# A macaron block on one core: rows moved to ScalarE, the MLP's first products split in three passes, the middle's norms made per sequence with roots on GpSimd

## The chip, the cores and the metric

The kernel runs on one core of a Trainium2 chip. Five engines work side by side, each on its own queue: TensorE (PE, with its weight loads listed as PEld), VectorE (DVE), ScalarE (ACT), GpSimd (POOL) and SyncE (SP), which issues DMAs. They wait for one another through semaphores. The metric is the device time of one execution in microseconds; the time before is the median of three runs, 1605.23 (1603.79 to 1606.14).

## The reference, cut to what matters

The input is 8 sequences of 512 tokens, 128 wide. Three blocks are chained with residuals, each on a normalised input:

```python
x = x + 0.5 * ffn(layernorm(x))
x = x + attn(layernorm(x))
x = x + 0.5 * ffn(layernorm(x))      # the same weights as the first ffn

# ffn, two layers; each layer:
h = shift_token(x)                   # the upper half of the columns comes from the token before
q, k, v = split(h @ wqkv)            # 8 heads of 64
q, k = l2norm(q) * qs, l2norm(k) * ks, then rotary_xpos
x = x + local_attention(q, k, v) @ wo    # window 64, looks one window back, softmax
h = layernorm(shift_token(x)) * g + b
a, g = split(h @ w1 + b1)            # 341 each
x = x + (a * gelu(g)) @ w2 + b2

# attn: layernorm, linear attention with relu features (16 heads of 8), wo, residual,
# layernorm, gelu MLP of 512, gelu on its output, residual
```

Everything is float32.

## The kernel before

The whole state stays on chip. X holds the residual stream, Y a block's running state; each has one tile of 128 tokens by 128 columns per quarter of a sequence. A block ("first" f=0 and "last" f=1) walks over 16 **units**: 8 sequences of layer 0, then 8 of layer 1. A unit has four **steps** s, one per tile of 128 tokens. The work is pipelined by hand: during unit i the projections, the rotation and the scores of unit i run (`U0`), the end of attention of unit i-1 (`U1`), and the MLP of unit i-2 (`U2`). `pipeline` writes out units 0 and 1, loops over units 2 to 14, and writes out unit 15 and two **drain** units that finish what is left. Every engine has its own `body` with the same skeleton, and its queue is in the order in which that body is written; nothing is scheduled later. So the order in the code and the semaphore waits set everything.

In one step PE makes the three projections of a tile (`product`, line 698: three fp32r passes, high and low parts of input and weight), turns queries and keys (`turn`, L705), makes scores on top of a mask product (L769, L778), turns the probabilities (L712), projects the heads' output (L808) and multiplies probabilities and values (L835). ACT makes the squares (L936), copies tiles out of PSUM and takes the exponentials (L929). DVE multiplies by the rotary tables (L1062, L1065), sums squares (L1098), takes row maxima (L1104), copies probabilities (L1089), adds the projected output into Y (L1131). POOL adds the two rotary halves (L1278) and multiplies by the inverse norms (L1287), which DVE finishes at L1084 and which come for two tiles at a time, in steps 1 and 3. PE's `turn` in step 2 waits for the multiplication that follows the norms of step 1.

The MLP of a unit: its shifted rows come by DMA, DVE takes statistics, POOL the root (L1297, a power of -0.5), ACT the normalised rows `hn` (L966); in step 1 PE transposes them, ACT copies the result `h2T`, and PE makes six products `hidden` (L686), two in step 1 and four in step 2, each one fp32 product with weights that a DMA brings into `w1` for each unit. Gelu is on ACT (L908), the gate on DVE (L1046, `gated`), the second product on PE (L723), the last additions on POOL.

At a block's start the rows of the normalised input are made on DVE from X, sequence by sequence (`rows`, L347), one sequence behind each of the first steps. The **middle** (the attention block) runs between: first a chain on DVE (`ln_chain` and `rsqrt_op`, three Newton steps on a bit trick) makes the means and inverse roots of all 32 tiles at once, for two nested norms; then eight attention steps; a second chain; eight MLP steps; a third chain, whose rows start the last block. PE, ACT and DVE run the middle, POOL rests.

Of the kernel before, what the change touches and what calls it, by code (L numbers as in the profile page):

```python
# [27 lines left out]
P = 128  # L28
# [19 lines left out]
ZEROS, SETS = 8, 3 + 7 * DEPTH  # L48
EARLY_SETS = 3 + 6
# [17 lines left out]
def constants():  # L67
# [21 lines left out]
    mask = np.zeros((P, 2, 2, P), f)  # L89
    mask[:, :, :, :] = np.where(seen, 0.0, MASKED)[:, None, None, :]  # L90
    mask[:, 1, :, :] += np.where(c < WINDOW, MASKED, 0.0)[:, None, :]
# [26 lines left out]
def build(nc, t, out):  # L118
    with ExitStack() as ctx:
# [21 lines left out]
        w1 = sb("w1", [P, 2 * HID])  # L141
        w2 = sb("w2", [P, DEPTH, 3, D])
        ropeL = sb("ropeL", [P, DEPTH, TILES, 2, 2, DH])
        mask = sb("mask", [P, 2, 4 * P], BF16)
# [38 lines left out]
        h2T = sb("h2T", [P, N])  # L183
# [19 lines left out]
        mask32 = tables[:, 4 * TILES * DH:].rearrange("p (a n) -> p a n", a=2)  # L203
# [9 lines left out]
        rstdA = sb("rstdA", [P, SEQS * TILES])  # L213
        rstdB = sb("rstdB", [P, SEQS * TILES])
        tmpA = sb("tmpA", [P, 3, SEQS * TILES])
        aden = sb("aden", [P, TILES, AH])

        nA = sq[:, N:2 * N].rearrange("p (t d) -> p t d", t=TILES)
        n1T = h2T
# [30 lines left out]
        w1_in, w1_ready, g_done, yT_done = sem("w1_in"), sem("w1_ready"), sem("g_done"), sem("yT_done")  # L250
        b2_added, w2_ready, ff_evac = sem("b2_added"), sem("w2_ready"), sem("ff_evac")
        a_ln = sem("a_ln")
# [19 lines left out]
        def pipeline(eng, body, after={}):  # L272
# [7 lines left out]
            with eng.Fori(2, UNITS - 1) as i:  # L280
                body(i, True, True, True)
# [62 lines left out]
        def rows(src, j, rstd, dst, done):  # L344

            for n in range(TILES):
                nc.vector.tensor_scalar(dst(n), tile_of(src, j, n), col_of(meanA, j, n), col_of(rstd, j, n),  # L347
                                        ALU.subtract, ALU.mult).then_inc(done, 1)
# [12 lines left out]
        def mlp_steps(eng, step):  # L361
            step(0, 0, True, True, False)
            step(1, 1, True, True, True)
            with eng.Fori(1, SEQS // 2 - 1) as m:
# [6 lines left out]
        def middle_pe(pe):  # L371
# [6 lines left out]
            def attention(j, cur, nxt, prev):  # L378
                if cur:
                    pe.wait_ge(en1T, j + 1)  # L380
# [45 lines left out]
            def mlp(k, par, cur, nxt, prev):  # L426
                if cur:
                    pe.wait_ge(en2T, k + 1)
                    for c in range(AFC):
                        wait(pe, egelu, AFC * (k - 1) + c + 1)  # L430
                        nc.tensor.matmul(ps[:, 1 + c, :], wa1[:, c * P:(c + 1) * P], n1T[:, :], start=True, stop=True).then_inc(pw1, 1)  # L431
# [19 lines left out]
        def middle_act(act):  # L451
            def rows_out(ready, count, done):

                act.wait_ge(ready, count)
                nc.scalar.activation(n1T[:, :], ps[:, 0, :], ACT.Identity, bias=ab[:, :], scale=ag[:, :]).then_inc(done, 1)

            def attention(j, cur, nxt, prev):
# [8 lines left out]
                if cur:  # L466
                    act.wait_ge(pqT, j + 1)
                    nc.scalar.copy(qpT, ps[:, 4, :]).then_inc(eqT, 1)

            def mlp(k, par, cur, nxt, prev):  # L470
# [6 lines left out]
                if prev:  # L477
                    act.wait_ge(aout, k)
                    nc.scalar.activation(out2, out2, ACT.Gelu).then_inc(eout, 1)

# [5 lines left out]

        def middle_dve(dve):
            seq_of = lambda src, j: src[:, bass.ds(j, 1), :].rearrange("p a n -> p (a n)")

            def attention_in(j):  # L490

                rows(X, j, rstdB, lambda n: nA[:, n, :], an1)

            def attention(j, cur, nxt, prev):
# [24 lines left out]
                if cur:  # L519
# [4 lines left out]
                    rows(X, j, rstdA, lambda n: tile_of(Y, j, n), ay)  # L524
                if prev:
                    dve.wait_ge(aadd, j)
                    row_stats(Y, j - 1)

            def mlp_in(k):
                rows(Y, k, rstdA, lambda n: nA[:, n, :], an2)  # L530

            def finish(k):
# [5 lines left out]
                row_stats(X, k)  # L538

# [12 lines left out]
            ALL = SEQS * TILES  # L552
            st, m, v, ra, rb, d = statsA[:, :, :], meanA[:, :], varA[:, :], rstdA[:, :], rstdB[:, :], tmpA

            dve.wait_ge(astat, STATS0 + ALL)
            ln_chain(dve, achain, CHAIN0, st, m, v, ra, d, 1e-5)
            c = CHAIN0 + CHAIN
            dve.wait_ge(achain, c)
            nc.vector.tensor_tensor(d[:, 0, :], ra, ra, ALU.mult).then_inc(achain, 1)
            dve.wait_ge(achain, c + 1)  # L560
            nc.vector.tensor_tensor(d[:, 0, :], d[:, 0, :], v, ALU.mult).then_inc(achain, 1)
            dve.wait_ge(achain, c + 2)
            nc.vector.tensor_scalar(d[:, 1, :], d[:, 0, :], 1e-6, None, ALU.add).then_inc(achain, 1)
# [819 lines left out]
```

## Time and profile before

| what | value |
|---|---|
| median of three runs | 1605.23 us |
| the profiled execution, its span | 1605.38 us, 1603.5 us |
| PE busy | 1421.4 us, 89% |
| DVE busy | 1151.1 us, 72% |
| ACT busy | 1130.5 us, 70% |
| POOL busy | 955.6 us, 60% |
| first loop (units 2 to 15), about | 125 to 690 us |
| middle, about | 742 to 890 us |
| last block's loop, about | 981 to 1548 us |

The profile's times are counted from the start of the span. A line such as `337.22 1.91 POOL L1287 ... [4.53 <-DVE rn L1084]` reads: at 337.22 us POOL was busy for 1.91 us with the instructions of line 1287; before that it had been idle for 4.53 us, and what ended the wait was DVE's instruction of line 1084. A number behind an x counts instructions that stand in one line. Matmuls overlap, so the distance from one start to the next tells what one costs, and not the busy time of each. In the list of stretches the last columns are the granted TensorE clock (1.00 is full speed), the DMA share and GB/s.

### The profile page before, as it was taken

How to read it: one execution, taken by the hardware profiler on the slowest of the kernel's cores; microseconds unless marked ns; L12 is line 12 of the kernel's file. 1: busy time of each engine (PE TensorE's matmuls, PEld its weight loads, DVE VectorE, ACT ScalarE, POOL GpSimd, SP SyncE). 2: the span in 40 equal slices, each digit the busy share in tenths (PEclk: the TensorE clock that was granted, in tenths of full speed). 3: DMA queues.
4: the chain of work that ended last, by engine and by line, in shares of the span. 5: the costliest groups of instructions: out<-in, count | busy, mean ns of one | idle time of the engine just before them, and what ended most of it. 6: DMA issues, size and time to landing. Idle time of an engine off the chain costs nothing.

```text
span 1603.5 us, 43441 instructions
## 1 busy us (share of the span) xinstructions
PE 1421.4 (89%) x15128; PEld 1100.3 (69%) x15128; DVE 1151.1 (72%) x2384; ACT 1130.5 (70%) x3498; POOL 955.6 (60%) x838
## 2 busy tenths in 40 slices
PE   3679999999999999976879578999999999999996
PEld 2567777777777777754847356777777777777773
DVE  6897777777777777755744698777777777777762
ACT  2558888888888888841234266888888888888872
POOL 3556777777777777740000256777777777777762
PEclk8789999999999999988989789999999999999998
DMA  5110111111111111110000111111111111111111
GB/s 207 24 43 21 45 45 45 44 44 43 45 45 45 45 45 45 40 38 1 0 1 0 29 25 47 46 45 45 45 45 45 45 45 45 45 45 43 37 33 68
DMA packets 94277, 67.46 MB, mean 42 GB/s; under 512 B 73232, under 2 KB 73360, under 8 KB 94096
## 3 DMA queue, kind: packets, MB, share of 16 engines
q1 hardware_dynamic: 93018, 66.47, 16.1%
q8 instruction: 32, 0.52, 0.1%
q10 hardware_dynamic: 1206, 0.29, 0.1%
q14 instruction: 21, 0.17, 0.0%
HBM read 7.34 MB, written 2.10 MB: 6 GB/s over the span
## 4 chain that ended last, share of the span: by engine, by line
PE 35%; DVE 8%; ACT 8%; issue 4%; POOL 1%; DMA 0%; SPq 0%; DVEq 0%; POOLq 0%; ACTq 0%
PE ps L698 6%; PE ps L686 6%; ACT pr L929 5%; PE ps L712 3%; PE ps L723 3%; PE ps L778 3%; PE ps L705 3%; PE ps L835 2%; PE ps L431 2%; PE ps L440 2%; PE ps L808 2%; DVE nmax L1104 2%; DVE Y L347 1%; DVE ss L1098 1%; PE ps L383 1%
## 5 line engine op out<-in xcount | busy, mean ns | idle before, releaser
L1278 POOL TENSOR_TENSOR rot<-t,rot 128x512 f32<-128x512 f32 x256 | 327.6, 1280 | 186.8 <-DVE rot L1065 186.8
L1287 POOL TENSOR_TENSOR rot<-rot,rn 128x1024 f32<-128x1024 f32 x128 | 244.6, 1911 | 289.1 <-DVE rn L1084 282.4
L929 ACT ACTIVATE pr<-ps,nmax 128x128 f32<-128x128 f32 x1024 | 361.7, 378 | 75.4 <-DVE nmax L1104 75.4
L1305 POOL TENSOR_TENSOR pr<-pr,rs 128x512 f32<-128x512 f32 x256 | 261.9, 1044 | 87.0 <-DVE rs L1149 87.0
L1062 DVE TENSOR_TENSOR t<-ps,ropeL 128x512 f32<-128x512 f32 x256 | 175.4, 685 | 78.6 <-ACT sq L936 72.3
L698 PE MATMUL ps<-wqkv_hi,hT_hi 128*128 (+1 forms) x384 | 201.4, 524 | 26.5 <-DVE rot L1065 15.1
L929 ACT ACTIVATION_READ_ACCUMULATOR pr<-ps,nmax 128x1 f32 x1024 | 222.5, 217 | 0.0
L686 PE MATMUL ps<-h2T,w 128*128 128x512 f32 (+1 forms) x384 | 203.7, 632 | 7.2 <-ACT h2T L972 6.6
L1104 DVE TENSOR_REDUCE nmax<-ps 128x8 f32<-128x1024 f32 x128 | 156.3, 1221 | 40.3 <-PE ps L778 36.6
L835 PE MATMUL ps<-pT,Vm 128*64 128x64 f32 x2048 | 138.4, 233 | 47.0 <-DVE pT L1089 43.1
L1065 DVE TENSOR_TENSOR rot<-ps,ropeL 128x512 f32<-128x512 f32 x256 | 174.3, 681 | 0.0
L835 PEld LDWEIGHTS ps<-pT,Vm 128*64 128x64 f32 x2048 | 112.4, 141 | 66.6 <-issue 59.3
L698 PE MATMUL ps<-wqkv_hi,hT_lo 128*128 (+1 forms) x384 | 156.3, 407 | 0.0
L698 PE MATMUL ps<-wqkv_lo,hT_hi 128*128 (+1 forms) x384 | 155.6, 405 | 0.0
L1098 DVE TENSOR_REDUCE ss<-sq 128x16 f32<-128x1024 f32 x128 | 154.8, 1209 | 0.0
L1046 DVE SCALAR_TENSOR_TENSOR yT<-ps,cols,gS 128x512 f32<-128x512 f32 (+1 forms) x96 | 71.4, 746 | 113.1 <-PE ps L686 110.7
L778 PE MATMUL ps<-kT,qT 64*64 64x128 f32 x4096 | 139.7, 274 | 8.9 <-ACT qT L944 8.7
L705 PEld LDWEIGHTS ps<-ids,rot 128*128 128x128 f32 x1024 | 119.7, 143 | 37.7 <-POOL rot L1287 12.2
L712 PE MATMUL ps<-ids,pr 128*128 128x128 f32 x1024 | 144.7, 280 | 0.7 <-POOL pr L1305 0.7
L705 PE MATMUL ps<-ids,rot 128*128 128x128 f32 x1024 | 141.5, 277 | 4.1 <-POOL rot L1287 3.0
L808 PE MATMUL ps<-wo,oT 128*128 (+1 forms) x1024 | 135.4, 275 | 5.6 <-DVE hT_lo L1158 5.6
L712 PEld LDWEIGHTS ps<-ids,pr 128*128 128x128 f32 x1024 | 111.4, 140 | 39.8 <-issue 34.6
(150 smaller groups left out, 2865.2 us busy)
## 6 DMA issues: line engine op xcount, KB each, us to landing
Vm<-Vs SPq DMA_DIRECT2D x224, 128.0 KB, 2.4
w<-w1all SPq DMA_DIRECT2D x32, 341.0 KB, 2.6
yst<-Y SPq DMA_DIRECT2D x32, 128.0 KB
h<-Y SPq DMA_DIRECT2D x30, 128.0 KB
yst<-Y SPq DMA_DIRECT2D x32, 112.0 KB
h<-Y SPq DMA_DIRECT2D x32, 112.0 KB
out<-X SPq DMA_DIRECT2D x8, 256.0 KB, 2.1
Y<-in_wqkv SPq DMA_DIRECT2D x2, 768.0 KB, 7.9
```

The lines of the kernel that those rows point to most:

```text
L686: nc.tensor.matmul(bank[0:rows, :], w1[:, h * HID + off:h * HID + off + rows], h2T[:, :], start=True, stop=True).then_inc(w1_ready, 1)
L698: mm = nc.tensor.matmul((bQ, bK, bV)[n], h[:, s * P:(s + 1) * P], w[:, layer, n * INNER:(n + 1) * INNER].rearrange("p a n -> p (a n)"), st ...
L705: mm = nc.tensor.transpose(bT[n][:, c * P:(c + 1) * P], rot[:, ts, n, c * P:(c + 1) * P], eye[:, :])
L712: mm = nc.tensor.transpose(bT[b][:, n * P:(n + 1) * P], pr[:, tp % 2, 4 * b + n, :], eye[:, :])
L778: mm = nc.tensor.matmul(bS[h][toks, pair * P:(pair + 1) * P], qT[head, pair, toks], kT[head, pair, ts * P + w * WINDOW:ts * P + w * WINDOW ...
L835: mm = nc.tensor.matmul(bT[0][head, pair * P + w * WINDOW:pair * P + (w + 1) * WINDOW], (Vs if w else Vm)[:, tp, pair * P + h * DH:pair * ...
L929: e = nc.scalar.activation(pr[:, ts % 2, b, :], bS[h][:, pair * P:(pair + 1) * P], ACT.Exp, bias=nmax[:, 4 * h + pair:4 * h + pair + 1], a ...
L1062: nc.vector.tensor_tensor(t1[:, n, :, :], bank.rearrange("p (h d) -> p h d", h=HEADS), cosines.unsqueeze(1).to_broadcast([P, HEADS, DH]), ...
L1104: nc.vector.tensor_reduce(nmax[:, :], bS2, AX.X, ALU.max, negate=True).then_inc(nmax_ready, 1)
L1278: nc.gpsimd.tensor_tensor(rot[:, s, n, :], t1[:, n, :, :].rearrange("p h d -> p (h d)"), rot[:, s, n, :], ALU.add).then_inc(added[n], 1)
L1287: nc.gpsimd.tensor_tensor(both, both, rn[:, tn // 2, (tn % 2) * 2 * HEADS:(tn % 2 + 1) * 2 * HEADS] .unsqueeze(2).to_broadcast([P, 2 * HEA ...
L1305: nc.gpsimd.tensor_tensor(p4, p4, rs[:, 4 * b:4 * b + 4].unsqueeze(2).to_broadcast([P, 4, P]), ALU.mult).then_inc(pn_done, 1)
```

## The change

Five things change.

1. **First MLP products.** `h2T` is split into a high part (ACT's cast to fp32r) and a low part (DVE: PSUM minus the high part), and the weights likewise. Each `hidden` product becomes three fp32r passes. ACT's cast stands ahead of the first half of the exponentials of step 1 instead of behind it. DVE's new instruction stands in step 1 behind the probability copies; the addition into Y (`projected`) moves there too, ahead of the rotation of the queries.
2. **Weights.** The DMA of `w1` for every unit goes. Once per layer and block ACT casts the weights and POOL subtracts, and the loop over units is cut in two at the change of layer.
3. **Rows on ACT.** The rows at a block's start, and those that the middle's attention puts into Y, are made by ACT as scale and shift (`scaled_rows`) instead of by DVE.
4. **The middle's norms.** The first chain runs for seven of eight sequences, in the last drain unit of the first block (`entry_norms`); all other norms are made per sequence: DVE aggregates the statistics (`aggregate`), POOL takes the roots (`middle_norms`). The middle's two loops are written out.
5. **Mask.** One copy of 128 columns is kept, and the mask product reads it four times over; its table in HBM is smaller.

```diff
-                    nc.tensor.matmul(bank[0:rows, :], w1[:, h * HID + off:h * HID + off + rows], h2T[:, :],
-                                     start=True, stop=True).then_inc(w1_ready, 1)
+                    cut = slice(h * HID + off, h * HID + off + rows)
+                    nc.tensor.matmul(bank[0:rows, :], w1_hi[:, cut], h2T_hi[:, :], start=True, stop=False)
+                    nc.tensor.matmul(bank[0:rows, :], w1_lo[:, cut], h2T_hi[:, :], start=False, stop=False)
+                    nc.tensor.matmul(bank[0:rows, :], w1_hi[:, cut], h2T_lo[:, :], start=False, stop=True).then_inc(w1_ready, 1)
...
-                                nc.tensor.matmul(bS[h][toks, :], eyeb[head, head], mask[head, 1 if s == 2 and w == 0 else 0, :],
+                                nc.tensor.matmul(bS[h][toks, :], eyeb[head, head], mask[head, 1 if s == 2 and w == 0 else 0, :].unsqueeze(1).to_broadcast([DH, PAIRS, P]),
...
# ACT
+                    if s == 1 and U2:
+                        act.wait_ge(h2T_ready, unit - 1)
+                        nc.scalar.copy(h2T_hi[:, :], bV).then_inc(h2T_evac, 1)
                     if qs:
                         exponentials(0)
-                    if s == 1 and U2:
-                        act.wait_ge(h2T_ready, unit - 1)
-                        nc.scalar.copy(h2T[:, :], bV).then_inc(h2T_evac, 1)
...
+                    if f == 0 and isinstance(i, int) and i == 1:
+                        for j in range(3 + s, 4 + s if s < 3 else SEQS):
+                            first_rows(0, j)
+                    elif f == 1 and isinstance(i, int) and i < 2 and TILES * i + s + 1 < SEQS:
+                        first_rows(1, TILES * i + s + 1)
...
+            def mlp_weights(f, layer):
+                if f == 0 and layer == 0:
+                    act.wait_ge(tables_set, SETS)
+                wait(act, w1_ready, 6 * (UNITS * f + SEQS * layer))
+                nc.scalar.copy(w1_hi[:, :], w1all[:, layer, :]).then_inc(w1_hi_set, 1)
...
+        def scaled_rows(act, j, done):
+            for n in range(TILES):
+                nc.scalar.activation(tile_of(Y, j, n), tile_of(X, j, n), ACT.Identity, bias=col_of(shiftA, j, n),
+                                     scale=col_of(rstdA, j, n)).then_inc(done, 1)
...
# DVE
+                    if s == 1 and U2:
+                        dve.wait_ge(h2T_evac, unit - 1)
+                        nc.vector.tensor_tensor(h2T_lo[:, :], bV, h2T_hi[:, :].bitcast(F32), ALU.subtract).then_inc(h2T_done, 1)
+                    if s == 1 and U1 and U2:
+                        projected()
...
                     if s == 0 and drain == 1:
-                        residuals(f, 4, SEQS - 1)
+                        residuals(dve, f, 4, SEQS - 1)
+                        if f == 0:
+                            entry_norms(dve)
...
+        def aggregate(dve, j, count):
+            dve.wait_ge(astat, count)
             for n in range(TILES):
+                nc.vector.bn_aggr(mvA[:, j * TILES + n, :], statsA[:, j * TILES + n, :]).then_inc(moments, 1)
...
# POOL
+                for kind, seqs in ((0, range(SEQS - 1, SEQS)), (1, range(SEQS)), (2, range(SEQS))):
+                    for j in seqs:
+                        ...
+                        pool.wait_ge(moments, TILES * ((0 if kind == 0 else SEQS * (kind - 1) + j + 1) + 1))
+                        k = step(v, mvA[:, cols4, 1], (epsilon, tiny, epsilon)[kind][:, :], ALU.add)
+                        k = step(ra, v, minus_half[:, :], ALU.pow, k)
+                        if kind != 1:
+                            n = step(sh, mvA[:, cols4, 0], minus_one[:, :], ALU.mult)
+                            n = step(sh, sh, ra, ALU.mult, n)
...
# SP
-                        sp.dma_start(w1[:, :], w1all[:, bass.ds(layer, 1), :]).then_inc(w1_in, 16)
...
# the pipeline, and the middle's loops
-            with eng.Fori(2, UNITS - 1) as i:
+            with eng.Fori(2, SEQS + 2) as i:
+                body(i, True, True, True)
+            after.get(SEQS + 1, nothing)()
+            with eng.Fori(SEQS + 2, UNITS - 1) as i:
                 body(i, True, True, True)
...
-            with eng.Fori(1, SEQS - 1) as j:
+            for j in range(1, SEQS - 1):
                 step(j, True, True, True)
```

In the loop, DVE's queue in step 1 before, from the second probability copy to the inverse norms (`rtmp`, `rn`); `t` and `rot` are the queries' rotation, Y the projected output:

```order
L1089 COPY pT<-ps 128x512 [waits pT_ready1]
L1062 ISA [waits added0,sq_done0]
L1062 TENSOR_TENSOR t<-ps,ropeL 128x512
L1065 ISA
L1065 TENSOR_TENSOR rot<-ps,ropeL 128x512
L1131 ISA [waits wo_ready]
L1131 TENSOR_TENSOR Y<-ps,Y 128x128
L1079 ISA
L1080 TENSOR_TENSOR rtmp<-rn 128x32 [waits root_done]
```

The same place in the changed kernel:

```order
L1175 COPY pT<-ps 128x512 [waits pT_ready1]
L1205 TENSOR_TENSOR h2T_lo<-ps,h2T_hi 128x512 [waits h2T_evac]
L1180 ISA [waits wo_ready]
L1180 TENSOR_TENSOR Y<-ps,Y 128x128
L1148 ISA [waits added0,sq_done0]
L1148 TENSOR_TENSOR t<-ps,ropeL 128x512
L1151 ISA
L1151 TENSOR_TENSOR rot<-ps,ropeL 128x512
L1165 ISA
L1166 TENSOR_TENSOR rtmp<-rn 128x32 [waits root_done]
```

One 128x512 instruction is new ahead of the rotation, the addition into Y stands ahead of the rotation instead of behind it, and the inverse norms stand behind all of them in both.

At the end of the first block, DVE's queue in the last drain unit before: the last statistics of X, then the three gates of the last unit (`yT`), then the residual of the last sequence:

```order
L342 BN_STATS statsA<-X 128x6 [waits ax1]
L342 BN_STATS statsA<-X 128x6 x3
L1046 SCALAR_TENSOR_TENSOR yT<-ps,cols,gS 128x512 [waits g_done,w1_ready] x2
L1046 SCALAR_TENSOR_TENSOR yT<-ps,cols,gS 85x512 [waits g_done,w1_ready]
L1165 SCALAR_TENSOR_TENSOR X<-Y,X 128x512 [waits y_final]
```

There now, from the end of the chain for seven sequences (34 instructions of 28 columns stand ahead of `h2T_lo`) to the middle's first rows (`sq`):

```order
L112 SCALAR_TENSOR_TENSOR tmpA<-tmpA 128x28 [waits achain]
L114 SCALAR_TENSOR_TENSOR rstdB<-tmpA,rstdB 128x28 [waits achain]
L375 TENSOR_TENSOR rstdB<-rstdB,rstdA 128x28 [waits achain]
L376 SCALAR_TENSOR_TENSOR shiftA<-meanA,rstdA 128x28
L1205 TENSOR_TENSOR h2T_lo<-ps,h2T_hi 128x512 [waits achain,shiftA_set,h2T_evac]
L1132 SCALAR_TENSOR_TENSOR yT<-ps,cols,gS 128x512 [waits g_done,w1_ready] x2
L1132 SCALAR_TENSOR_TENSOR yT<-ps,cols,gS 85x512 [waits g_done,w1_ready]
L390 TENSOR_SCALAR sq<-X,meanA,rstdB 128x128 [waits norms0]
```

The chain moved from behind the residual of the last sequence to ahead of the last unit's low part, and the middle's first rows follow the gates directly.

## Rows read from the trace of the kernel before

**Rows 1.** Stretches: length, busy us (xinstructions) of PE, PEld, DVE, ACT, POOL; clock

```profile
125.00:690.00 565.00, 548.34 (x6265) 424.95 (x6263) 417.10 (x798) 470.38 (x1496) 412.36 (x365) 1.00 0.18 44
...
744.40:812.00 67.60, 58.11 (x404) 52.50 (x404) 47.54 (x157) 17.91 (x31) 0.00 (x0) 0.98 0.00 0
```

**Rows 2.** Chain of waits, one loop unit: start us, us, engine tile line

```profile
1117.56 1.22 DVE nmax L1104
```

**Rows 3.** Timeline, PE, one loop unit: start us, us, engine line op out<-in

```profile
339.21 0.63 PE L705 MATMUL ps<-ids,rot 128*128 128x128 f32 x4
339.72 1.13 PE L686 MATMUL ps<-h2T,w 128*128 128x512 f32 x2
340.68 0.60 PE L705 MATMUL ps<-ids,rot 128*128 128x128 f32 x4
341.04 0.48 PE L698 MATMUL ps<-wqkv_hi,hT_hi 128*128 x1
341.36 0.40 PE L698 MATMUL ps<-wqkv_lo,hT_hi 128*128 x1
341.59 0.40 PE L698 MATMUL ps<-wqkv_hi,hT_lo 128*128 x1
341.98 1.09 PE L686 MATMUL ps<-h2T,w 128*85 128x512 f32 x2
343.00 0.41 PE L769 MATMUL ps<-mask,eyeb 64*64 64x512 bf16 x4
```

**Rows 4.** The timeline, weight loads of PE, same unit

```profile
339.17 0.42 PEld L705 LDWEIGHTS ps<-ids,rot 128*128 128x128 f32 x4 [0.24 <-POOL rot L1287]
```

**Rows 5.** The timeline, DVE, same unit

```profile
333.78 1.27 DVE L1089 COPY pT<-ps 128x512 f32<-128x512 f32 x2
...
334.97 0.68 DVE L1062 TENSOR_TENSOR t<-ps,ropeL 128x512 f32<-128x512 f32 x1
...
336.80 0.19 DVE L1084 SCALAR_TENSOR_TENSOR rn<-rtmp,rn 128x32 f32<-128x32 f32 x1
```

**Rows 6.** The timeline, POOL, same unit

```profile
328.17 1.02 POOL L1297 TENSOR_TENSOR rstd<-var,minus_half 128x4 f32<-128x4 f32 x1
...
337.22 1.91 POOL L1287 TENSOR_TENSOR rot<-rot,rn 128x1024 f32<-128x1024 f32 x1 [4.53 <-DVE rn L1084]
```

**Rows 7.** Stretches, L347's instructions alone: length, DVE busy (xinstructions), clock

```profile
66.60:125.00 58.40, 22.26 (x24) 0.88 0.16 39
...
901.30:981.10 79.80, 26.20 (x28) 0.84 0.12 28
```

**Rows 8.** The timeline, ACT, end of the first block

```profile
715.78 1.65 ACT L966 ACTIVATE hn<-h,shift,rstd 128x128 f32<-128x128 f32 x4 [4.74 <-POOL shift L1299]
```

**Rows 9.** The timeline, end of the first block and entry of the middle

```profile
712.43 0.38 DVE L1127 BATCH_NORM_AGGREGATE mv<-stats 128x2 f32<-128x6 f32 x4 [0.16 <-DVEq L1125]
...
714.51 2.41 DVE L342 BATCH_NORM_STATS2 statsA<-X 128x6 f32<-128x128 f32 x12
...
719.33 7.57 PE L686 MATMUL ps<-h2T,w 128*128 128x512 f32 x12 [0.68 <-ACT h2T L972]
...
727.74 2.75 PEld L723 LDWEIGHTS ps<-w,yT 128*128 128x128 f32 x24 [1.70 <-DVE yT L1046]
...
734.37 0.21 DVE L293 TENSOR_TENSOR tmpA<-statsA 128x32 f32<-128x32 f32 x1
...
741.23 1.11 DVE L347 TENSOR_SCALAR sq<-X,meanA,rstdB 128x128 f32<-128x128 f32 x4
...
742.40 1.12 PE L375 MATMUL ps<-ids,sq 128*128 128x128 f32 x4 [11.71 <-DVE sq L347]
```

**Rows 10.** The timeline, between the middle's halves and behind the middle

```profile
820.39 1.12 PE L375 MATMUL ps<-ids,sq 128*128 128x128 f32 x4 [6.35 <-DVE sq L347]
...
889.05 0.22 DVE L293 TENSOR_TENSOR tmpA<-statsA 128x32 f32<-128x32 f32 x1
...
901.26 0.79 PE L698 MATMUL ps<-wqkv_hi,hT_hi 128*128 128x512 f32 x1 [1.40 <-DVE hT_lo L1158]
```

More of the change, by code:

```diff
@@ L88, in constants @@
     seen = (a <= c) & (c <= a + WINDOW)
-    mask = np.zeros((P, 2, 2, P), f)
-    mask[:, :, :, :] = np.where(seen, 0.0, MASKED)[:, None, None, :]
-    mask[:, 1, :, :] += np.where(c < WINDOW, MASKED, 0.0)[:, None, :]
+    mask = np.zeros((P, 2, P), f)
+    mask[:, :, :] = np.where(seen, 0.0, MASKED)[:, None, :]
+    mask[:, 1, :] += np.where(c < WINDOW, MASKED, 0.0)
     hm = np.arange(P) // ADH
@@ L363, in mlp_steps @@
             step(1, 1, True, True, True)
-            with eng.Fori(1, SEQS // 2 - 1) as m:
+            for m in range(1, SEQS // 2 - 1):
                 step(2 * m, 0, True, True, True)
@@ L490, in attention_in @@
             def attention_in(j):
-                rows(X, j, rstdB, lambda n: nA[:, n, :], an1)
+                dve.wait_ge(norms[0], j + 1)
+                mean = (lambda n: col_of(meanA, j, n)) if j < SEQS - 1 else (lambda n: mvA[:, j * TILES + n, 0:1])
+                rows(X, j, mean, rstdB, lambda n: nA[:, n, :], an1)
             def attention(j, cur, nxt, prev):
@@ L622, in body @@
                             sp.dma_start(Vm[0:WINDOW, s, :], Vs[WINDOW:P, s - 1, :]).then_inc(vm_in[s], 16)
-                    if s == 3 and U1:
-                        wait(sp, w1_ready, 6 * (UNITS * f + i - 1))
-                        layer = (i - 1) // SEQS
-                        sp.dma_start(w1[:, :], w1all[:, bass.ds(layer, 1), :]).then_inc(w1_in, 16)
             def i_next(i, f):
@@ L640, in _ @@
             load(wqkv_in[:, 0, :], t["wqkv"][:, 0, :], first_in)
-            load(tables, t["tables"], tables_in)
+            load(tables[:, 0:4 * TILES * DH + 2 * P], t["tables"], tables_in)
             load(vecs[:, :], t["vecs"].partition_broadcast(P), tables_in)
@@ L1249, in _ @@
             dve.wait_ge(tables_in, 16 * TABLES)
-            for half in range(2):
-                nc.vector.tensor_copy(mask[:, :, half * 2 * P:(half + 1) * 2 * P], mask32).then_inc(tables_set, 1)
+            nc.vector.tensor_copy(mask[:, :, :], mask32).then_inc(tables_set, 1)
             rope_tables(0)
@@ L1330, in after_first, with middle_norms, step @@
                 pool.wait_ge(tables_set, SETS)
+            def middle_norms():
+                done = [0]
+                def step(out, a, b, op, after=None):
+                    if after is not None:
+                        pool.wait_ge(pool_norm, after)
+                    nc.gpsimd.tensor_tensor(out, a, b, op).then_inc(pool_norm, 1)
+                    done[0] += 1
+                    return done[0]
+                for kind, seqs in ((0, range(SEQS - 1, SEQS)), (1, range(SEQS)), (2, range(SEQS))):
+                    for j in seqs:
+                        cols4 = slice(j * TILES, (j + 1) * TILES)
+                        v, ra, rb, sh = varA[:, cols4], rstdA[:, cols4], rstdB[:, cols4], shiftA[:, cols4]
+                        d = tmpA[:, 0, cols4]
+                        pool.wait_ge(moments, TILES * ((0 if kind == 0 else SEQS * (kind - 1) + j + 1) + 1))
[4 more added lines that the diff above has]
+                            n = step(sh, sh, ra, ALU.mult, n)
+                        if kind == 0:
+                            k = step(d, ra, ra, ALU.mult)
+                            k = step(d, d, mvA[:, cols4, 1], ALU.mult, k)
+                            k = step(d, d, tiny[:, :], ALU.add, k)
+                            k = step(rb, d, minus_half[:, :], ALU.pow, k)
+                            k = step(rb, rb, ra, ALU.mult, k)
+                        pool.wait_ge(pool_norm, done[0])
+                        pool.sem_inc(norms[kind], 1)
             split(0)
```

185 lines of the change are left out of this document (113 added, 72 removed).

## The prediction

> **What bounds the kernel now.** I read the busy time by stretch first, then the chain of waits through one unit of the loop, then the timelines of PE, DVE and POOL around the place where that chain leaves PE, and last the timeline of the block ends and of the middle. The stretch of the first loop shows PE busy nearly all the time at full clock [rows 1]: 548 of 565 us. A reader could stop there and call PE the bound, so that whatever PE saves is gained. The chain says less: in each unit it runs along PE from the second step round to the probabilities of step 0, then through ACT's exponentials and DVE's row maximum [rows 2], and only from there back to the MLP's first products. So a unit is a ring of two arcs, one of ACT, DVE and POOL, one of PE, and it shrinks only by what is taken from an arc.
>
> The seam between them is the turning of the queries' and keys' tile at the start of step 2. PE starts it at 339.21, the moment its previous products end [rows 3], yet its weight load had waited 0.24 us for POOL's multiplication by the inverse norms [rows 4]. That multiplication began 0.2 us after DVE finished the norms (336.80 + 0.19 against 337.22), took 1.91, and POOL had been idle 4.53 us before it [rows 6]. Both arcs thus arrive at the seam within a few hundredths. What is late on either side shows at once, what is early on one side alone is lost.
>
> Outside the loops the kernel is bound differently. At both block starts DVE's normalised rows take 0.93 us each [rows 7], against 0.28 for the same work where POOL rests (four in 1.11) [rows 9]. In the middle PE stands 11.71 us at the entry and 6.35 us between the halves, waiting for chains of tiny DVE instructions [rows 9, 10].
>
> **The change, part by part, against the profiled execution of 1605.4 us (span 1603.5 and 1.9 around it; the median of the runs, 1605.2, is the same within 0.2).**
>
> *The first MLP products.* An fp32 product costs PE 0.96 behind a transpose (339.72 to 340.68) and 1.02 with its wait for the next (341.98 to 343.00). Three passes of the kind that the projections already use cost 0.32 for the first behind a transpose and 0.23 for each other, 0.78 in all (341.04, 341.36, 341.59) [rows 3]. Four of a unit's six products stand behind the seam: one gains 0.18, one 0.24, two about 0.1, so that PE's arc is 0.6 shorter. The two ahead of it gain some 0.35 in time that ends in the wait for POOL.
>
> The third pass needs a rest part. DVE makes it in step 1, behind the two probability copies and ahead of Y and the queries' rotation; everything behind it moves by one such instruction. Two copies take from 333.78 to 334.97, 0.60 each [rows 5]; DVE's inverse norms, POOL's multiplication and PE's turning each come 0.6 later. That the addition into Y goes ahead of the rotation changes nothing for the norms, which stand behind both. ACT's cast now stands ahead of four exponentials, so these and the roots behind them come at most one 512-wide operation, 0.6, later; DVE arrives for the roots 0.6 later itself, so nothing is added. Sum: +0.6 on one arc, -0.6 on the other, nothing per unit. The bounds are -0.95 (PE's whole saving is gained) and +0.6 (PE's arc gives nothing back); I take 0 because the row nearest to the decision, the weight load that waits for POOL, says that there is no slack. Over 28 full units: 0, between -27 and +17.
>
> *Weights held on chip.* One transfer per unit goes; no engine waited for it, so nothing. Instead ACT casts and POOL subtracts the weights once per layer, four times. ACT's cast, 682 wide, lies between 0.6 (a 512-wide operation) and 1.65 (four 128-wide ones, [rows 8]); POOL's subtraction, by 1.91 for 1024 columns [rows 6], is 1.3. From nothing to 2 each; I take 0.7: +3.
>
> *Rows on ACT.* In the first start six sets of four rows leave DVE, 22.26 us, and in the second seven sets, 26.20 [rows 7]. They stood between one step's end and the next step's rotation, so they are on the path. ACT takes 1.65 for four such instructions [rows 8], and also in front of the squares that the rotation waits for. First start: 22.3 - 6 x 1.65 = 12.4 gained. Second: 26.2 - 7 x 1.65 = 14.6, less 3.6 since three of the sets stand in a unit where PE still waits for POOL: 11 gained. Bounds: nothing (the next engine is as late) and the full 22 and 26.
>
> *Entry of the middle.* The chain for seven sequences now runs in the drain, on DVE: from the last statistics' end (714.51 + 2.41 = 716.92), 33 instructions as before (734.37 to 741.23, 6.86) and a 34th: to 723.9. But the rest part of the last unit is queued behind it. The products that began at 719.33 begin at 724.7, 5.4 later; their 7.57 becomes some 6.9 (six products, 0.1 each); gating and second product end 3.8 after that (726.90 to 727.74, then 2.94), at 735.4 instead of 730.7. There the transposes of the middle follow at once, instead of at 742.40 [rows 9]. Gain 7, of which the chain would have given 12 if nothing had stood behind it.
>
> *Between the halves* 18 of the 33 instructions go, 3.7, and four aggregations come, 0.4 [rows 9]: 3.3 gained of the 6.35 us stop [rows 10]. *Behind the middle* the products of the second block need only the last sequence's statistics, its aggregation and a rest part (889.05 + 0.4 + 0.7, with the wake-ups 890.3) instead of chain, rows and transfer until 901.26 [rows 10]: 11 gained, since the first sequence's rows and transfer lie under the MLP's last steps.
>
> *POOL's roots.* A power costs 1.02 [rows 6], the other small operations 0.2 by my estimate, so 22 us for eight sequences twice. POOL did nothing in the middle, DVE was busy 47.5 of 67.6 us in the attention [rows 1]. The Trainium skill (SBUF — State Buffer, section "SBUF: two separate sides") has VectorE and GpSimd share one port pair as an exclusive lock: the later one stands still for the other's whole instruction. The block starts bear it out, where a row costs 0.93 instead of 0.28. By that rule all 22 us could land on DVE, 20 of them in its idle time; without it, none would. I take +1.
>
> The smaller mask and tables shorten loads ahead of the first product; nothing counted.
>
> Sum: 0 + 3 - 12.4 - 11 - 7 - 3.3 - 11 + 1 = -40.7, so **1565 us**.
>
> **The rivals.**
> *A, the loop keeps PE's saving.* If POOL's multiplication has more slack than the one load shows, or DVE's other waits shrink as PE comes earlier, a unit falls by up to 0.95: 28 x 0.95 = 27, 1538. For it: PE's share of the stretch. Against: the wait for POOL in the row at the seam.
> *B, the inserted instruction is not paid back.* If PE's arc does not shorten (the third product waits for DVE's gate, and each pass pays 0.32 as behind a transpose, 0.96 for three), the units grow by 0.6: +17, 1582. For it: the 0.16 us that PE waited before the product at 341.98 (341.82 by the passes' spacing).
> *C, the starts gain nothing*, since ACT's rows stand in the same serial place and its own exponentials bind: 1565 + 23 = 1588. Against: 1.65 is under half of what DVE paid.
> *D, slower than before.* The mask products now read one row four times over instead of a stored 512-wide one. Place: four steps of 28 units, 112 times, ahead of the scores on PE. It decides from 40.7 / 112 = 0.36 us a step; at half a microsecond the time is 1565 + 56 = 1621. Nothing in the trace shows such a read on PE; against it, DVE's rotation reads a repeated operand at 0.60 start to start, no more than a plain copy [rows 5].
>
> **How the numbers follow.** Forecast 0.52 (own range 1553 to 1577: 12 either way, half of what the starts give), A 0.24, B 0.14, C 0.04, D 0.04; 0.02 for a change that comes out even. The range takes in most of A and all of B: 1536 to 1586. A measurement of this kernel tells about 0.2%, 3 us, from no change. Above it ends D, and 0.01 of C for B and C together with dearer weights: slower 0.05, same 0.02, faster 0.93.
>
> **What would show it.** In the changed profile a loop unit should still take about 40.4 us (565 over 14 units, [rows 1]), with PE standing about a microsecond for POOL at the turning in step 2 and the three-pass products at 0.70 to 0.78. DVE's small chain should stand in the drain with the rest part of the hidden input right behind it, PE idle there until about 5 us later than now. The stops at the entry and behind the middle should be gone. The block starts should show four rows on ACT ahead of the squares, and none on DVE. A unit of 39.5 proves A, one of 41 B; mask products that take longer than 0.41 prove D. The forecast is wrong if the starts do not shrink by about 20 us together or if the unit moves by more than 0.4.

## The result and the profile after

The changed kernel takes 1554.4 us (median of 4 runs, 1553.9 to 1556.5) against 1605.5 for the kernel before in the same session: ratio 0.969, 95% interval 0.967 to 0.970, so 3.1% faster. The forecast was 1565 with a range of 1536 to 1586. The profiled execution has a span of 1554.7 us against 1603.5. The page of after begins like this:

```profile
span 1554.7 us, 43007 instructions
PE 1376.0 (89%) x15320; PEld 1124.0 (72%) x15320; DVE 1105.5 (71%) x2362; ACT 1158.7 (75%) x3590; POOL 986.8 (63%) x899
```

PE is busy for the same share of a shorter span. Where the 48.8 us went is read from marks on PE that both kernels have: the transposes of the hidden input (one set per unit), the middle's first transposes, the MLP's first product, the second block's first product, the end.

| stretch, from mark to mark | before | after | difference | forecast |
|---|---|---|---|---|
| start to the first hidden transposes | 131.9 | 127.2 | -4.7 | -12.4 |
| first loop, 13 units | 525.3 | 520.2 | -5.1 | 0, and half of +3 |
| drain and entry of the middle | 85.3 | 78.7 | -6.5 | -7 |
| attention and the stop between the halves | 80.0 | 73.6 | -6.4 | -3.3 + 1 |
| MLP of the middle to the second block's first product | 78.9 | 67.4 | -11.5 | -11 |
| from there to its first hidden transposes | 95.2 | 86.7 | -8.5 | -11 |
| second loop, 13 units | 527.6 | 520.2 | -7.5 | 0, and half of +3 |
| last unit, drain and end | 79.5 | 80.7 | +1.3 | 0 |

The medians differ by 51 us, where the forecast had 40.7. That it lies no further off is luck, since the errors offset each other: the starts gave 13.2 instead of 23.4, but the loops gave 12.5 where the forecast had +3, and the stretch with the stop between the halves gave 6.4 instead of 2.3.

The seam of the loop, which [rows 3] showed before, on PE's timeline of after (start, duration, line, operation; in brackets the idle time ahead and what ended it):

```profile
293.88 0.66 PE L759 MATMUL ps<-ids,rot 128*128 128x128 f32 x4 [0.94 <-POOL rot L1357]
294.29 0.48 PE L739 MATMUL ps<-h2T_hi,w_hi 128*128 128x512 f32 x1
294.61 0.40 PE L740 MATMUL ps<-h2T_hi,w_lo 128*128 128x512 f32 x1
294.84 0.40 PE L741 MATMUL ps<-h2T_lo,w_hi 128*128 128x512 f32 x1
295.07 0.60 PE L759 MATMUL ps<-ids,rot 128*128 128x128 f32 x4
...
296.21 0.44 PE L739 MATMUL ps<-h2T_hi,w_hi 128*85 128x512 f32 x1
...
297.05 0.41 PE L823 MATMUL ps<-mask,eyeb 64*64 64x512 bf16 x4
```

PE stands 0.94 us for POOL, as foretold. A product of three passes takes 0.78 (294.29 to 295.07) and 0.84 up to the mask product. The mask product, which now reads one row four times over, still takes 0.41: rival D is out.

What ends that wait is seen one step earlier, on DVE and then POOL, in the same unit of after; these rows answer to [rows 5, 6]:

```profile
285.63 1.21 DVE L1161 TENSOR_SCALAR ss<-ss 128x32 f32<-128x32 f32 x1
286.76 1.21 DVE L1195 TENSOR_REDUCE nmax<-ps 128x8 f32<-128x1024 f32 x1
287.89 1.27 DVE L1175 COPY pT<-ps 128x512 f32<-128x512 f32 x2
289.09 0.68 DVE L1205 TENSOR_TENSOR h2T_lo<-ps,h2T_hi 128x512 fp32r<-128x512 f32 x1
...
291.51 0.19 DVE L1170 SCALAR_TENSOR_TENSOR rn<-rtmp,rn 128x32 f32<-128x32 f32 x1
```

```profile
285.53 1.27 POOL L1348 TENSOR_TENSOR rot<-t,rot 128x512 f32<-128x512 f32 x1
291.92 1.90 POOL L1357 TENSOR_TENSOR rot<-rot,rn 128x1024 f32<-128x1024 f32 x1 [5.13 <-DVE rn L1170]
```

From the row maximum (286.76) to the inverse norms DVE has no gap, and POOL's multiplication begins 0.2 us behind them. And ahead of the row maximum stands the row that the prediction overlooked: an instruction on 32 columns (it bounds the sums of squares) that takes 1.21 us. POOL began an addition of 1.27 us just 0.10 us ahead of it. In the second layer's units DVE comes first, and there it takes 0.18 (DVE's row, then POOL's, of such a unit of after):

```profile
486.11 0.18 DVE L1161 TENSOR_SCALAR ss<-ss 128x32 f32<-128x32 f32 x1
```

```profile
486.13 1.29 POOL L1348 TENSOR_TENSOR rot<-t,rot 128x512 f32<-128x512 f32 x1
```

The kernel before has the slow form, 1.21 to 1.32, in 27 of its 28 full units (its DVE, then its POOL):

```profile
331.51 1.21 DVE L1075 TENSOR_SCALAR ss<-ss 128x32 f32<-128x32 f32 x1
332.64 1.21 DVE L1104 TENSOR_REDUCE nmax<-ps 128x8 f32<-128x1024 f32 x1
```

```profile
331.42 1.27 POOL L1278 TENSOR_TENSOR rot<-t,rot 128x512 f32<-128x512 f32 x1
```

This is the exclusive lock that the prediction cited from the Trainium skill (SBUF — State Buffer, section "SBUF: two separate sides") and weighed only for the middle. The trace agrees with it here: 0.18 or 1.21 for the same instruction, by which engine began first.

### The profile page after: what moved, and what is told of

Same layout as the page of the kernel before. It is cut to its first block and busy times, and to the rows that moved or that the text cites. A ratio compares the mean times of both kernels' runs of the same rounds, so it can differ in the third digit from the quotient of the medians.

```text
span 1554.7 us, 43007 instructions
## 1 busy us (share of the span) xinstructions
PE 1376.0 (89%) x15320; PEld 1124.0 (72%) x15320; DVE 1105.5 (71%) x2362; ACT 1158.7 (75%) x3590; POOL 986.8 (63%) x899
## 5 line engine op out<-in xcount | busy, mean ns | idle before, releaser
L752 PE MATMUL ps<-wqkv_hi,hT_hi 128*128 (+1 forms) x384 | 176.0, 458 | 27.3 <-DVE rot L1151 13.6
L889 PE MATMUL ps<-pT,Vm 128*64 128x64 f32 x2048 | 133.5, 228 | 17.8 <-DVE pT L1175 13.3
L832 PEld LDWEIGHTS ps<-kT,qT 64*64 64x64 f32 x4096 | 115.7, 133 | 41.2 <-issue 35.8
L889 PEld LDWEIGHTS ps<-pT,Vm 128*64 128x64 f32 x2048 | 108.3, 137 | 36.9 <-issue 29.7
```

What stands on the lines that cost most here:

```text
L752: mm = nc.tensor.matmul((bQ, bK, bV)[n], h[:, s * P:(s + 1) * P], w[:, layer, n * INNER:(n + 1) * INNER].rearrange("p a n -> p (a n)"), st ...
L832: mm = nc.tensor.matmul(bS[h][toks, pair * P:(pair + 1) * P], qT[head, pair, toks], kT[head, pair, ts * P + w * WINDOW:ts * P + w * WINDOW ...
L889: mm = nc.tensor.matmul(bT[0][head, pair * P + w * WINDOW:pair * P + (w + 1) * WINDOW], (Vs if w else Vm)[:, tp, pair * P + h * DH:pair * ...
```

## The experiments

Most are edits of the changed kernel (1554.4 us); one is an edit of the kernel before. Times are medians, ratios are against the kernel before, and the cuts of code are shortened.

**What the three passes give.** One fp32 product again in place of each three:

```
-  matmul(bank, w1_hi, h2T_hi); matmul(bank, w1_lo, h2T_hi); matmul(bank, w1_hi, h2T_lo)
+  matmul(bank, w1_hi, h2T_hi)      # w1_hi and h2T_hi kept in fp32
```

> The changed kernel with the first MLP products put back to one fp32 product each; the casts, the rest part on DVE and every wait stay. Theory (two arcs in series, and PE's arc alone gives the loop's gain): the arc of PE from the turning in step 2 to the output product of step 0 grows from 32.8 back to about 33.75 us, the unit from 40.1 (first layer) and 39.85 (second) by 0.9, the wait for POOL at the turning shrinks from 0.95 to about 0.5 because the two products ahead of it grow too, and 28 units and two drains make about 26 us: 1580. Rival (the loop's gain comes from something else, such as the different times of one DVE instruction in the two layers): units within 0.15 us of 40.1 and 39.85, time 1553 to 1558.

Measured: 1575.7 (ratio 0.981, 0.979 to 0.982), 21 us more than the changed kernel. PE at the turning of this run:

```profile
334.81 0.65 PE L757 MATMUL ps<-ids,rot 128*128 128x128 f32 x4 [0.62 <-POOL rot L1355]
335.30 1.02 PE L739 MATMUL ps<-h2T_hi,w_hi 128*128 128x512 f32 x2
336.16 0.60 PE L757 MATMUL ps<-ids,rot 128*128 128x128 f32 x4
...
337.29 1.07 PE L739 MATMUL ps<-h2T_hi,w_hi 128*85 128x512 f32 x2
338.29 0.41 PE L821 MATMUL ps<-mask,eyeb 64*64 64x512 bf16 x4
```

In the first layer the unit grows from 40.1 to 40.8. From the turning to step 0's output product PE takes 33.50 us instead of 32.81, and the output product to the turning stays at 7.29. So the passes are worth 0.7 us per unit there. (In the second layer they are worth 0.5, 33.38 against 32.87; most of its units grow by 0.3 more since the slow instruction of 32 columns stands there too in this run.) The fp32 product also slows its neighbours: the transposes ahead of it occupy 0.49 (334.81 to 335.30), with three passes 0.41. The kernel before took 33.77. The other 0.27 lie in the first 4 us behind the seam: its product at 341.98 began 0.16 late, and the one at 339.72 took 0.96 [rows 3] where the same product takes 0.86 here (335.30 to 336.16). These are short waits, gone probably because PE now arrives later there than the engines it waited for. The theory's 0.9 was too high.

**The slow instruction ahead of the row maximum.** In the changed kernel, in all units:

```
-  if s % 2 and U0: bounded_sums()          # ahead of the row maximum
+  if s == 1 and U0: bounded_sums()         # behind it (step 3 stays)
```

> The changed kernel with one DVE instruction of step 1, the bounding of the sums of squares (128x32), put behind the row maximum instead of ahead of it. Theory (that instruction takes 1.21 us instead of 0.18 when POOL's addition has begun just before it, in the first-layer units; in the second-layer units it slips in ahead): it takes 0.18 in all units, the row maximum begins 0.9 earlier, and the first-layer units fall from 40.1 to the second layer's 39.84 or a little below, no further since the hidden input's cast is next: 15 units by 0.26, 4 us, about 1550. Rival (the two layers differ by something else): first-layer units stay at 40.1, time 1554 within 1.

Measured: 1553.6 (ratio 0.966 to 0.969): the time is the rival's, the units move as in the theory. The first layer's units fall from 40.10 to 39.94, and the time from output product to turning is now 6.96 in both layers; but the first start grew by 2.1 us, probably since the roots now wait behind the row maximum there too, and that ate up what the loops gained. The row maximum was freed, but the next thing on DVE waits for ACT's copy of the hidden input. The same move in the kernel before, in the units with an MLP alone:

> The kernel before with the bounding of the sums of squares in step 1 put behind the row maximum, in the units that carry an MLP. Theory (there too it takes 1.21 us instead of 0.18, but PE came to the turning just when POOL had finished, so that an earlier POOL gives nothing at the seam, at most the 0.2 us of PE's small waits behind it): unit 40.3 to 40.5, 1600 to 1605. Rival (the lock was on the path of the kernel before, as the row maximum stands behind it on DVE): the unit falls by 0.5 to 0.9, 1580 to 1592.

Measured: 1578.6 (ratio 0.984, 0.983 to 0.986): 25 us from one moved line. The theory fell and the rival held, with a gain a little beyond its range. DVE and POOL of that run:

```profile
327.59 1.23 DVE L1104 TENSOR_REDUCE nmax<-ps 128x8 f32<-128x1024 f32 x1 [0.23 <-PE ps L778]
328.73 0.17 DVE L1075 TENSOR_SCALAR ss<-ss 128x32 f32<-128x32 f32 x1
```

```profile
327.31 1.27 POOL L1280 TENSOR_TENSOR rot<-t,rot 128x512 f32<-128x512 f32 x1
```

The row maximum began 0.28 us into POOL's addition and took its usual 1.23, so the addition does not hold it up; the instruction on 32 columns now comes behind the addition and takes 0.17. The first loop's unit is 39.54 instead of 40.47, and output product to turning 5.85 instead of 6.73, still with no wait of PE. The trace of the kernel before held the same answer: in its first full unit the instruction took 0.49 (at 129.81), output product to turning 5.84 and the unit 39.56. PE's own way to the turning hangs on the row maximum too: its products of probabilities and values wait for the copies behind it (0.62 at 375.09 in the kernel before), its MLP products for ACT's copy behind the exponentials (0.21 at 376.50). Both waits are gone in this run. Two arcs that meet within hundredths met because one instruction drove both.

**The hidden input ahead of the output product.** The bounding moved (units with an MLP), and PE's four transposes of the hidden input put ahead of the output product:

```
-  wo product; transposes of hn        +  transposes of hn; wo product
```

> The changed kernel with two moves in step 1 of the units that carry an MLP: the bounding of the sums of squares behind the row maximum (as in the run that moved it in all units), and on PE the transposes of the hidden input ahead of the output product instead of behind it. Theory (with the bounding out of the way the rest part waits 0.5 us for ACT's copy of the hidden input, and that for PE's transposes, which stand behind 0.9 us of output product): the time from the output product to the turning in step 2 falls by 0.5 us, the wait for POOL there from 0.95 to about 0.45, the unit from 39.9 to about 39.4: 28 units by 0.6 against the changed kernel, 1538. Rival (POOL's arc is bounded by ACT's roots or the copies, not by the hidden input): unit stays at 39.9, 1552.

Measured: 1531.6 (ratio 0.954 to 0.957), 23 us less than the changed kernel; the unit is 39.3. The theory had 39.4, but its wait was wrong: PE still stands 0.86 to 0.89 for POOL in most units, because PE's own chain moved up as well.

```profile
326.44 0.66 PE L759 MATMUL ps<-ids,rot 128*128 128x128 f32 x4 [0.89 <-POOL rot L1359]
```

**Rows of the starts.** Back on DVE:

> The changed kernel with the normalised rows of the two block starts back on DVE, where they stood before; everything else as changed. The prediction's term (-12.4 and -11 for the rows on ACT): 1554 + 23 = 1577. Theory after the comparison (the steps of the two starts shrank by 6.5 and 7.3 us only, since ACT's rows stand in front of the squares that the copies of queries and keys wait for): 1554 + 14 = 1568. Rival (the starts gained from the other edits and the rows on ACT are worth nothing): 1554 to 1557.

Measured: 1570.0 (ratio 0.976 to 0.979), 15.6 us more, near the theory and below the prediction's term; by the marks 8.9 in the first start and 8.1 in the second. The rows on ACT are worth two thirds of the forecast's 23. Then the same rows left on ACT but moved within their step, from behind the copy of the attention output to behind the copy of the values and the roots:

> The changed kernel with ACT's four-row sets of the two starts moved inside their step: behind the copy of the values and the roots instead of behind the copy of the attention output at the step's end. Theory (each set of 1.66 us stands in front of the next step's squares, and the scores wait for the copies behind these; in the middle of the step ACT waits 1.8 to 2.1 us for the probabilities and the row maximum): 12 sets leave the path in part, the two starts shrink by 8 to 18 us together, 1536 to 1546. Rival (the steps of the starts are set by DVE and POOL, and ACT's waits of 1.5 to 2 us at the copies of the queries only follow them): within 3 us of 1554.

Measured: 1544.0 (ratio 0.961 to 0.964), 10.4 us less than the changed kernel. A set of rows and the scores in step 3 of the second block's second unit of the changed kernel, then the scores here:

```profile
929.35 1.70 ACT L546 ACTIVATE Y<-X,shiftA,rstdA 128x128 f32<-128x128 f32 x4
933.42 1.10 PE L832 MATMUL ps<-kT,qT 64*64 64x128 f32 x32 [1.68 <-ACT qT L1009]
```

```profile
923.83 1.07 PE L832 MATMUL ps<-kT,qT 64*64 64x128 f32 x32
```

A set takes 1.65 to 1.70 us on ACT, as read from [rows 8]. In front of the squares and of the copies behind them, the scores wait 1.68; in ACT's idle time PE waits for nothing of it.

**The very start.** A wait added to POOL, for the first rows to be done:

```
+  pool.wait_ge(y_final, 1)
   split(0)
```

> The changed kernel with one wait added on POOL: the first split of the weights begins only when DVE has finished the first sequence's rows. Theory (at the very start POOL's 3.46 us subtraction holds DVE's four rows up, 4.21 us instead of 1.11, because the shorter table load lets it begin before them): the rows take 1.1 again, the first transposes stand at about 14.4 us instead of 17.3, everything behind comes 2.8 us earlier: about 1551.5. Rival (the first transposes are late because of the transfers into the staging tile): rows short, transposes still near 17, time unchanged at 1554.

DVE and POOL in the changed kernel, then in this run:

```profile
7.63 4.21 DVE L336 TENSOR_SCALAR Y<-X,mean,rstd 128x128 f32<-128x128 f32 x4
```

```profile
7.80 3.46 POOL L1395 TENSOR_TENSOR wqkv_lo<-Y,wqkv_hi 128x1536 fp32r<-128x1536 f32 x1 [7.35 <-ACT wqkv_hi L1095]
```

```profile
7.70 1.11 DVE L336 TENSOR_SCALAR Y<-X,mean,rstd 128x128 f32<-128x128 f32 x4
```

```profile
9.60 3.42 POOL L1395 TENSOR_TENSOR wqkv_lo<-Y,wqkv_hi 128x1536 fp32r<-128x1536 f32 x1 [9.15 <-ACT wqkv_hi L1095]
```

The first transposes stand at 14.27 instead of 17.31, but the edit is not what did it. ACT's copy of the weights, which POOL waits for in any case, ended later than the rows here because the weights landed later. They landed early in four of the ten profiled executions of the changed kernel and its edits, and the first transposes then stand at 17.3 to 17.6; in the other six, of which three lack this wait, at 14.2 to 14.4. The lock is seen, the wait's worth isn't; and of the 3.0 us only 0.9 were left at the first hidden transposes. One run of 1554.4 against 1554.4 decides nothing.

**The drain.** DVE's chain of 34 behind the rest part:

> The changed kernel with DVE's chain of 34 small instructions for the middle's entry put behind the rest part of the last hidden input instead of ahead of it. Theory (in the drain PE stands 6.71 us because the rest part is queued behind the chain): the first products of the drain begin at the time of the copy of the hidden input, some 5 us earlier; the chain then delays the gating, so that about 3 to 4 us of it are left at the middle's first products: 1550.5. Rival (what the drain gains comes back whole as a wait for the chain at the entry): 1554 within 1.

One run of 1551.5. By the marks 3.0 less at the middle's first transposes, of which 0.5 lie ahead of the edit's place, between the last unit and the first drain unit, where most runs without this edit are as short; 2.1 are left at the second block's first product. PE in the changed kernel:

```profile
715.53 0.77 PE L739 MATMUL ps<-h2T_hi,w_hi 128*128 128x512 f32 x1 [6.71 <-DVE h2T_lo L1205]
...
723.38 2.94 PE L777 MATMUL ps<-w,yT 128*128 128x128 f32 x24 [0.94 <-DVE yT L1132]
726.16 0.60 PE L418 MATMUL ps<-ids,sq 128*128 128x128 f32 x4
```

And with the chain behind it:

```profile
709.27 0.77 PE L739 MATMUL ps<-h2T_hi,w_hi 128*128 128x512 f32 x1 [1.49 <-DVE h2T_lo L1205]
...
718.18 4.57 PE L777 MATMUL ps<-w,yT 128*128 128x128 f32 x24 [1.86 <-DVE yT L1132]
722.59 0.60 PE L418 MATMUL ps<-ids,sq 128*128 128x128 f32 x4
```

The products begin 2.6 us behind the transposes of the hidden input instead of 7.8, so 5.2 sooner, but the second product waits 0.9 longer for the gating, which now stands behind the chain, and it takes 4.57 instead of 2.94 (last section).

**All together**, and the next step: behind the rest part the inverse norms on DVE, and ACT's roots ahead of the exponentials.

> The changed kernel with the edits of four runs together: the first split of the weights behind the first rows, the bounding behind the row maximum and the hidden input's transposes ahead of the output product (units with an MLP), ACT's rows inside the steps of the starts, the entry chain behind the rest part. Theory (the edits stand in different stretches, so their gains add: 23 in the loops, 10 in the starts, 3 in the drain, and 1 to 2 of the very start): 1516 to 1519. Rival (the gains overlap, for instance since the loops' gain stood partly in the starts): 1522 to 1530.

Measured: 1514.9 (ratio 0.942 to 0.946), 39.5 us less than the changed kernel where the single runs gave 36: the gains add.

```
-  rest part; Y; turned(0); inverse_norms    +  rest part; inverse_norms; Y; turned(0)
-  exponentials(0); roots(0)                 +  roots(0); exponentials(0)
```

> As the run with all edits, and in step 1 the inverse norms stand on DVE behind the rest part, ahead of Y and the queries' rotation, with ACT's roots for them ahead of the first four exponentials instead of behind these. Theory (after the earlier edits PE still waits 0.87 us at the turning in step 2 for POOL's multiplication, which needs the inverse norms and nothing of the rotation that stands ahead of them on DVE; it then starts 1.5 us earlier, and PE comes last at the seam): the wait goes to 0 to 0.1, the unit from 39.25 to about 38.4, 28 units by 0.85: 24 us less than the run with all edits, about 1493. Rival (the roots delay the exponentials by 0.5 us and the rotation comes 0.6 later, and one of these sets the next step): half of it or less is left, 1503 to 1516.

Measured: **1503.7** (ratio 0.937, 0.935 to 0.938), 11 us less, not 24: the rival. The unit falls only from 39.3 to 39.0. PE no longer waits at the turning, but right behind it:

```profile
315.57 0.60 PE L759 MATMUL ps<-ids,rot 128*128 128x128 f32 x4
316.63 0.49 PE L739 MATMUL ps<-h2T_hi,w_hi 128*128 128x512 f32 x1 [0.46 <-ACT gS L973]
```

ACT's Gelu, which has to read out the PSUM bank that this product writes, is late next. This version beats both kernels by 3.3% and 6.3%.

## Why the prediction came out near, and where it failed

- *The loop, forecast 0: the step that failed.* Its own test was a unit that moves by more than 0.4. The first layer of the first loop stays just within it, 40.47 to 40.10; its second layer, 39.84, and the second loop, by 0.57 in the mean, do not. The picture of two arcs in series holds, and the term that failed is PE's arc. In the first layer the arc of DVE and POOL grew by 0.55, as forecast (0.6). PE's arc shrank by 0.96, not 0.6: 0.7 by the passes, near the forecast, and 0.27 by short waits behind the seam, which the prediction had at nothing; 0.10 of them stood in the 0.96 that it read as the price of an fp32 product. The remaining 0.2 to 0.3 in the second layer go with the lock: there DVE begins first, and its arc grows by 0.23 only.
- *"No slack" at the seam* was read from a weight load's wait and taken as a balance of two independent arcs. The moved line in the kernel before shows that both hung on DVE's row maximum. The overlooked row is the one of 1.21 us for 32 columns.
- *Weights, +3.* ACT's cast took 0.77 and POOL's subtraction 1.38 to 1.63, inside the bounds; the unit at the change of layer takes 40.50, 0.4 more than the ones before it.
- *Rows on ACT, forecast -12.4 and -11: mis-sized, and the other test failed.* The starts did not shrink by 20 us together but by 13.2. Put back, the rows cost 8.9 and 8.1. The durations were right. That DVE's rows lay on the path in full, and that a set in front of ACT's squares, for which the scores wait, costs no more than its 1.65, was assumed; which of the two gave less isn't separated. (The 3.6 taken off the second start comes from no row.) The move inside the step, worth 10.4, shows what the placing in front of the squares costs. In the profiled execution the very start also lost 2.9 us to the lock, of which about 0.9 stayed: the weights had landed early. The prediction had put the smaller loads at nothing; whether they are the cause of the landing isn't shown.
- *Entry, -7: 6.5.* The chain in the drain with the rest part behind it, and PE's wait (6.71), came as foretold. The six products at the drain take 6.91 (715.53 to 722.44) against 7.57 before [rows 9], as forecast, though most of them run at the lower clock (last section).
- *Between the halves, -3.3 + 1: -6.4.* The stop fell from 6.35 [rows 10] to 3.11, as forecast. The attention itself shrank by another 3.1, which the prediction had at nothing. It isn't the 32 rows that left DVE for ACT there too: between its ends the attention takes 8.11 us a step in both kernels (755.40 to 763.51 before, 737.25 to 745.36 now). 1.9 of it lie in the first step, 6.27 before and 4.35 now, and there PE's clock differs: behind the stop of 11.71 us [rows 9] it was 0.58 in the mean, so for the most part at its lower level, and now, with the second product right ahead, it is 1.00; the same eight products behind the first transposes take 3.56 and 1.97. At the end a wait for DVE is 0.5 shorter (1.56 before, 1.06 now), and the last product takes 1.16 at 1.00 instead of 1.87, most of it at 0.50. So taking out the stop at the entry gave more than the stop itself. The lock's microsecond didn't show: POOL worked 12.4 us in that stretch, and a step takes no longer for it.

```profile
797.78 1.11 PE L418 MATMUL ps<-ids,sq 128*128 128x128 f32 x4 [3.11 <-DVE sq L390]
727.80:792.20 64.40, 55.88 (x401) 51.03 (x401) 44.69 (x163) 29.75 (x62) 12.36 (x24) 1.00 0.00 1
726.20:730.50 4.30, 3.24 (x22) 2.82 (x20) 3.50 (x6) 1.27 (x2) 1.27 (x1) 1.00 0.01 4
```

(A row of PE's timeline and two of the busy times by stretch of after, the second the first step: PE, PEld, DVE, ACT, POOL, clock. Below, the first step of the kernel before.)

```profile
742.40:748.60 6.20, 5.33 (x20) 4.28 (x21) 2.43 (x6) 0.78 (x1) 0.00 (x0) 0.58 0.01 3
```

- *Behind the middle, -11: -11.5.* One stop, of 3.63 us, is left, and its cause was forecast: the rest part behind the last statistics on DVE.

```profile
867.16 0.50 PE L752 MATMUL ps<-wqkv_hi,hT_hi 128*128 128x512 f32 x1 [3.63 <-DVE hT_lo L1255]
```

- *Rivals.* A (the loop keeps PE's saving) was about half true: 0.4 to 0.6 of its 0.95. B and D are out. C holds in part: the starts gave 13.2 of 23.4.

What stays open: what makes the weights land early at the very start, and why the second layer's units slip ahead of POOL in some executions (39.84) and not in others (40.02). It is a race of hundredths: in the run with the wait at the very start both engines begin at 565.38 in such a unit, DVE's instruction takes 1.32, and the unit 40.02.

## What to carry to other kernels

Before calling two arcs balanced, look for one instruction that both follow, and read every row ahead of it against its size: 1.21 us for 32 columns is a wait that no idle time shows. When a chain is moved into a gap, ask what is queued behind it on its engine; when rows go to another engine, put them where that engine waits, not where they stood on the first. An earlier landing can make a program later, if it lets another engine begin first.

## What the runs showed of the hardware

The same DVE instruction on 32 columns takes 1.21 us where POOL's addition began 0.10 us ahead of it, and 0.18 where it began 0.02 behind; four rows beside POOL's subtraction take 4.21 instead of 1.11. The row maximum, read from PSUM, takes 1.23 beside the same addition, as ever. Second, PE's clock in the drain depends on more than how early its work starts:

```profile
715.60:720.70 5.10, 5.10 (x12) 3.98 (x13) 0.75 (x1) 1.37 (x2) 0.00 (x0) 0.50 0.00 0
723.50:726.00 2.50, 2.50 (x23) 2.50 (x24) 0.84 (x4) 0.00 (x0) 0.00 (x0) 1.00 0.00 0
```

```profile
718.20:722.50 4.30, 4.30 (x24) 4.30 (x25) 0.95 (x4) 0.00 (x0) 0.00 (x0) 0.60 0.00 0
```

(Busy times by stretch: the first products of the drain and its second product in the changed kernel, then the second product with the chain behind the rest part; the third number from the end is the granted clock.) After PE's stop of 6.71 us the first products run at 0.50, 1.2 GHz. The second product runs at 1.00, 2.4 GHz, in the changed kernel. In the run with the chain behind the rest part, where PE had stood 1.86 us instead of 0.94 ahead of it, the mean is 0.60, so most of it ran at 1.2 GHz: 1.6 of the 5.2 us won went there. The longer stop alone doesn't explain it. With all edits together PE stood 2.58 us at the same place, and the product ran at full clock:

```profile
700.17 2.94 PE L777 MATMUL ps<-w,yT 128*128 128x128 f32 x24 [2.58 <-DVE yT L1132]
```

What decided between the two isn't shown. At that place the entry took 14.3 us from the hidden transposes to the middle's, against 15.9 with the slow product and 18.4 in the changed kernel.
